# Where VectorE quantises: a weight tile and an activation tile placed elsewhere among the row maxima, and the last tile's rounding on VectorE

## The chip, the cores and the metric

The kernel runs on one core of one Trainium2 chip. The core has five engines that run side by side and signal each other by semaphores: PE (TensorE, matrix products and transposes), DVE (VectorE), ACT (ScalarE), POOL (GpSimd) and SP (SyncE, here a queue of transfers). What is measured is the device time of one execution in microseconds; less is better. The median of three runs of the kernel before is 505.35 us (505.19 to 506.03).

## What is computed

The input is x, of 4 batches, 512 positions and 512 features. Two residual blocks follow each other:

```python
h = layernorm(x)
qkv = h @ w_qkv                       # 16 heads of 32
q, k = rotary(rmsnorm(q)), rotary(rmsnorm(k))
x = x + softmax(causal(q @ k.T / sqrt(32))) @ v @ w_out
h = layernorm(x)
# per block of 128 features: s = max|h| / 448; round(h / s) to fp8 e4m3; times s
x = x + quant_dequant(h) @ quant_dequant(weight).T
```

The weight of the second block is quantised in the same way, in blocks of 128 along its rows.

## The kernel before

The work is a chain of 16 steps. Step s = 4b + hg handles the head group hg (4 heads) of batch b. All instructions are in an order written by hand, one list for each engine; there is no scheduler, so an instruction waits behind everything that stands ahead of it in its engine's list.

In each step PE does two phases.

- The first phase is the scores phase. PE computes the projections q, k, v for step s + 2 in 16 products (lines 479 to 481, three matmuls each, as float32 is split in a high and a low part). Between them stand 11 score units for step s (line 509), the transposes of q and k of step s + 1 (line 494), and at the end the transpose of the row maxima (line 516). DVE takes a row maximum of every unit (`row_max`, line 1387). There are two banks for the scores, so unit u waits for the row maximum of unit u - 2. The row maxima of units 7 to 10 are over 512 columns.
- The second phase is the attention phase. PE recomputes the scores transposed (lines 528, 533), ACT takes the exponentials (line 1059), and PE multiplies them with v and sums them (line 553). Between these stand other products: the output projection of the batch before (lines 568 to 572), transposes, or the second feed-forward block of the batch before (lines 587 to 602).

The feed-forward block of batch b - 1 lies in steps 6 and 7, 10 and 11, and 13, two tiles of 128 positions in each. For every tile DVE quantises in six pieces (`ffn_quant`, k = 0 to 5): block maximum (line 1414), scale (1416), reciprocal (1418), product (1420), exponent bits (1423), step (1425). POOL then rounds by adding and subtracting the step (`round_fp8`, lines 1817 and 1820). After that POOL works on rotary and the norm of the heads of step s + 2: cosine part (line 1802), sine part (line 333), power (line 1793, 5.4 us), product (line 1810). DVE adds the two parts (`rotated`, line 1369) as soon as the sine part is there. At the end of the step DVE adds the products to the residual (`ffn_sum`, line 1454). PE begins the next step only when these sums are done (`step_start`, waits on `s_acc`).

The feed-forward weight has four tiles, quantised once, wholly on DVE (`wffn_scale`, `wffn_round`, nine pieces). PE transposes tile 2 in step 4 and tile 3 in step 5, in both at the beginning of the attention phase. Step 5 also begins only when DVE has added the first two tiles of the output projection (`out_sum`, line 1461, semaphore `s_x1`).

In the last batch the tiles are handled one by one (`late_...`): DVE finds the scales, ACT scales (line 1138), DVE computes the steps, POOL rounds in three instructions (`late_round`, lines 1903 to 1907), PE transposes, ACT copies the high part (line 1143), DVE forms the low part (`late_x_lo`, line 1720), PE multiplies (line 419), and DVE adds (`late_sum`, line 1725). The work items are w = 0 to 5.

Of the kernel before, what the change touches and what calls it, by code (L numbers as in the profile page):

```python
# [7 lines left out]
ALU = mybir.AluOpType  # L8
# [7 lines left out]
P = 128  # L16
# [4 lines left out]
G = D // P  # L21
# [61 lines left out]
def build_program(nc, x, w_qkv, w_out, q_gamma, k_gamma, w_ffn, rope, out):  # L83
    with ExitStack() as ctx:
# [1247 lines left out]
        def _(dve):  # L1332
# [103 lines left out]
            def ffn_shift(p):  # L1436
                dve.wait_ge(s_frs, p + 1)
                dve.scalar_tensor_tensor(out=f_nm[:], in0=f_mv[:, :, 0], scalar=-1.0, in1=f_rs[:],
                                         op0=ALU.mult, op1=ALU.mult).then_inc(s_fnm, 1)

            def ffn_quant(p, t, k):
                if k == 0:
                    dve.wait_ge(s_h2, TT * p + t + 1)
                val, step = quant_bufs(t)
                quantise(k, val, scl[:, t, :], s_q[t], QC * p, val, step)
# [17 lines left out]
            def ffn_stats(p, t):  # L1463
                dve.wait_ge(s_x1, TT * p + t + 1)
                dve.bn_stats(f_st[:, t, :], x1[:, t, :]).then_inc(s_fst, 1)

            def wffn_scale(t):
                dve.wait_ge(s_wffn_ld, 16 * TT)
                for k in range(QC_V - 1):
                    quantise(k, wffn_stage[t], scl[:, 0, :], s_wq, (QC + 1) * t)  # L1470

            def wffn_round(t):
                at = (QC + 1) * t
                quantise(QC_V - 1, wffn_stage[t], scl[:, 0, :], s_wq, at)
                dve.wait_ge(s_wq, at + QC_V)
                dve.tensor_tensor(y[:], y[:], mag[:], ALU.add).then_inc(s_wq, 1)
                dve.wait_ge(s_wq, at + QC_V + 1)
                dve.tensor_tensor(y[:], y[:], mag[:], ALU.subtract).then_inc(s_wq, 1)
                dve.wait_ge(s_wq, at + QC)
                dve.tensor_tensor(wffn_stage[t].rearrange("p (g n) -> p g n", g=G), y[:].rearrange("p (g n) -> p g n", g=G),  # L1480
                                  scl[:, 0, :].unsqueeze(2).to_broadcast([P, G, P]), ALU.mult).then_inc(s_wq, 1)
                dve.wait_ge(s_wq, at + QC + 1)

            def wffn_split(t):
                dve.wait_ge(s_wffn_hi, t + 1)
# [44 lines left out]
            def body(b, first, last):  # L1530
                for hg in range(FIRST_STEPS if first else 0, G):
                    s = 4 * b + hg
                    more2 = not (last and hg >= 2)
                    if last and hg == 2:
                        return
                    half = hg - ffn_from(last)
                    quant = [2 * half, 2 * half + 1] if half in (0, 1) and not first else []
                    for u in range(NS):
                        row_max(s, hg, u)
                        if u == 5 and not (last and hg == 3):  # L1540
                            qk_lo(s + 1)
                        if half == 0 and u == 0 and not first:
                            ffn_shift(b - 1)
                        if quant and 1 <= u <= QC_V:
                            ffn_quant(b - 1, quant[0], u - 1)
                        if quant and u > QC_V:
                            ffn_quant(b - 1, quant[1], u - QC_V - 1)
                    if hg == 0 and not last:
                        ln_stats(b + 1)
                    if quant:  # L1550
                        for k in range(NS - 1 - QC_V, QC_V):
                            ffn_quant(b - 1, quant[1], k)
                    if hg > 0 and more2:
                        square_sums(s + 2)
                    for k in range(4):
                        normalise(s - 1, k)
                    if hg == 0 and more2:
                        square_sums(s + 2)
                    if s in WFFN_AT:
                        wffn_split(WFFN_AT[s])  # L1560
                    if hg == 0 and not last:
                        ln_shift(b + 1)
                    if s == 4:
                        wffn_scale(3)
                    if s in (3, 4):
                        wffn_round(s - 1)
                    if first and hg == 3:
                        for g in range(G):
                            dve.wait_ge(s_wout_hi, g + 1)
                            dve.tensor_tensor(wout_lo[:, g], xh[:, g], f(wout_hi[:, g]), ALU.subtract).then_inc(s_wout_lo, 1)  # L1570
                    if quant:
                        ffn_sum(b - 1, quant[0])
                    if more2:
                        rotated(s + 2)
                    if hg == 0 and not first:
                        for t in range(TT) if last else (0, 1):
                            out_sum(b - 1, t)
                            ffn_stats(b - 1, t)
                        if last:
                            ffn_moments(b - 1)  # L1580
                    if hg == 1:
                        if not first and not last:
                            for t in (2, 3):
                                out_sum(b - 1, t)
                                ffn_stats(b - 1, t)
                            ffn_moments(b - 1)
                        if not last:
                            h_lo(b + 1, range(TT))
                    if quant:
                        ffn_sum(b - 1, quant[1])  # L1590
# [120 lines left out]
            def late_steps(w):  # L1711
                dve.wait_ge(s_z[w], 7)
                dve.tensor_scalar(late_step[w].bitcast(I32), late_val[w].bitcast(I32), EXPONENT_BITS, None,
                                  ALU.bitwise_and).then_inc(s_z[w], 1)
                dve.wait_ge(s_z[w], 8)
                dve.tensor_scalar(late_step[w], late_step[w], FP8_MIN_NORMAL, ROUND_4BIT, ALU.max, ALU.mult).then_inc(s_z[w], 1)

            def late_x_lo(w):
                dve.wait_ge(s_xhi, w + 1)
                dve.tensor_tensor(hT_lo[:, LATE[w]].rearrange("p g n -> p (g n)"), late_bank[w][:],  # L1720
                                  f(hT_hi[:, LATE[w]]).rearrange("p g n -> p (g n)"), ALU.subtract).then_inc(s_xlo, 1)

            def late_sum(w):
                dve.wait_ge(s_lff, w + 1)
                dve.tensor_tensor(x1[:, LATE[w], :], late_bank[w][:], x1[:, LATE[w], :], ALU.add).then_inc(s_fin, 1)
# [53 lines left out]
            late_x_lo(3)  # L1779
            late_block_scales(5)  # L1780
            late_steps(5)
            late_sum(2)
            late_x_lo(4)
            late_x_lo(5)
            late_sum(3)
            late_sum(4)
# [4 lines left out]
        def _(pool):  # L1791
# [127 lines left out]
            late_round(3)  # L1919
            last_power(3)  # L1920
            late_round(4)
            late_round(5)


_NAMES = ["L0_attn_x", "L0_attn_w_qkv", "L0_attn_w_out", "L0_attn_q_gamma", "L0_attn_k_gamma", "L0_ffn_weight"]
# [16 lines left out]
```

## Time and profile before

| quantity | value |
|---|---|
| median of three runs | 505.35 us |
| the profiled execution's own time | 507.57 us |
| its span | 505.8 us |
| granted TensorE clock, mean | 0.993 |
| PE busy | 465.9 us (92%) |
| DVE busy | 396.7 us (78%) |
| POOL busy | 279.6 us (55%) |
| ACT busy | 228.0 us (45%) |
| chain that ended last: PE, DVE, POOL | 62%, 22%, 5% |

The span is the time from the first to the last recorded instruction. Busy shares are averages over steps with different limits, so they don't say which engine is waited for in a step. For that one reads the order in time, where each instruction shows its start, its duration and, in square brackets, how long its engine had been idle and for whom it had waited.

### The profile page before, as it was taken

To read this page: it belongs to the slowest core of one execution; us is meant where nothing else is said; L and a number is where in the kernel's file an instruction comes from. 1 tells how busy PE (TensorE), PEld (TensorE's weight loads), DVE (VectorE), ACT (ScalarE), POOL (GpSimd) and SP (SyncE) were. 2 spreads that over 40 slices of the span, in tenths; PEclk is the share of its full clock that TensorE was granted. 3 is DMA by queue.
4 is the path that set the end of the run, shared out by engine and by line. 5 is a ranking of instruction groups with operands and counts; after the bars stand their busy time and mean duration, and the time that the engine had idled before them with its cause. 6 is when DMAs were issued, how large, how long until landed. Compare 5 with 4: busy or idle time off the path is not lost.

```text
span 505.8 us, 9106 instructions
## 1 busy us (share of the span) xinstructions
PE 465.9 (92%) x3268; PEld 345.5 (68%) x3268; DVE 396.7 (78%) x1029; ACT 228.0 (45%) x477; POOL 279.6 (55%) x197
## 2 busy tenths in 40 slices
PE   0998898999997999898999999898999989899997
PEld 0997666667674967566585968576686855558765
DVE  4899788876899668888886768878865788875783
ACT  2733366455536236353535445353534336254440
POOL 5277807592828083593928382684927268231362
PEclk9999999999999899999999999999999999999999
DMA  8806314423443130403473130403352040602002
GB/s 232 278 23 154 76 33 104 137 64 76 135 96 113 38 90 6 101 23 84 116 225 80 47 80 18 105 6 85 125 153 59 10 101 17 167 22 106 1 1 83
DMA packets 31901, 43.90 MB, mean 87 GB/s; under 512 B 7408, under 2 KB 12400, under 8 KB 31856
## 3 DMA queue, kind: packets, MB, share of 16 engines
q1 hardware_dynamic: 26048, 36.36, 26.7%
q10 hardware_dynamic: 5808, 6.95, 5.0%
q8 instruction: 26, 0.43, 0.4%
q14 instruction: 19, 0.16, 0.1%
HBM read 13.80 MB, written 4.19 MB: 36 GB/s over the span
## 4 chain that ended last, share of the span: by engine, by line
PE 62%; DVE 22%; POOL 5%; issue 4%; ACT 3%; DMA 2%; SPq 0%; ACTq 0%; POOLq 0%; DVEq 0%
PE sp L509 7%; PE pv L553 6%; PE gp L479 6%; PE tp L533 6%; DVE sp L1387 5%; PE dn L553 5%; PE gp L480 5%; PE gp L481 5%; PE tp L528 3%; PE tp L494 2%; ACT prob L1059 1%; DVE qkT_lo L1376 1%; DMA xh<-in_L_attn_x 1%; PE sp L568 1%; PE sp L572 1%
## 5 line engine op out<-in xcount | busy, mean ns | idle before, releaser
L1387 DVE CUSTOM_DVE_ANT_0 sp<-sp,mask_q 128x128 f32<-128x128 f32 (+3 forms) x256 | 121.4, 511 | 37.2 <-PE sp L509 35.7
L1059 ACT ACTIVATE prob<-tp 128x512 f32<-128x512 f32 x150 | 87.6, 600 | 60.7 <-PE tp L533 59.5
L479 PE MATMUL gp<-wqkv_hi,hT_hi 128*128 128x384 f32 x248 | 88.6, 357 | 5.1 <-DVE x L1461 3.0
L1793 POOL TENSOR_TENSOR ss<-ss,half_neg 128x32 f32<-128x32 f32 (+1 forms) x17 | 87.7, 5156 | 2.0 <-DVE ss L1630 1.7
L480 PE MATMUL gp<-wqkv_lo,hT_hi 128*128 128x384 f32 x248 | 84.7, 341 | 0.0
L481 PE MATMUL gp<-wqkv_hi,hT_lo 128*128 128x384 f32 x248 | 84.1, 339 | 0.0
L509 PE MATMUL sp<-k_stack,q_stack 96*128 96x128 f32 (+3 forms) x256 | 75.8, 352 | 8.1 <-DVE rowmax L1387 7.5
L1802 POOL TENSOR_TENSOR rot<-qk,rope_c 128x512 f32<-128x512 f32 x30 | 39.0, 1323 | 65.1 <-ACT qk L1034 61.2
L533 PE MATMUL tp<-q_stack,k_stack 97*128 97x384 f32 (+2 forms) x240 | 70.7, 361 | 0.0
L1034 ACT COPY qk<-gp 128x256 f32<-128x256 f32 x62 | 23.3, 375 | 87.6 <-PE gp L481 85.4
L509 PEld LDWEIGHTS sp<-k_stack,q_stack 96*128 96x128 f32 x256 | 44.7, 193 | 23.6 <-DVE rowmax L1387 21.8
L479 PEld LDWEIGHTS gp<-wqkv_hi,hT_hi 128*128 128x128 f32 x248 | 47.7, 193 | 14.5 <-issue 12.3
L480 PEld LDWEIGHTS gp<-wqkv_lo,hT_hi 128*128 128x128 f32 x248 | 47.8, 193 | 2.3
L481 PEld LDWEIGHTS gp<-wqkv_hi,hT_lo 128*128 128x128 f32 x248 | 47.3, 191 | 0.0
L333 POOL TENSOR_TENSOR tmp<-qk,rope_s 128x256 f32<-128x256 f32 x56 | 40.5, 755 | 6.6 <-DVE ss L1362 6.6
L528 PEld LDWEIGHTS tp<-ident_bf,mask_q 128*128 128x128 bf16 x150 | 14.4, 96 | 40.2 <-issue 21.7
L528 PE MATMUL tp<-ident_bf,mask_q 128*128 128x256 bf16 (+1 forms) x150 | 39.1, 261 | 2.9 <-ACT prob L1059 1.7
L553 PE MATMUL pv<-prob,v 128*32 128x512 f32 (+3 forms) x480 | 41.3, 439 | 0.0
L553 PE MATMUL dn<-prob,ones 128*32 128x512 f32 (+3 forms) x480 | 40.8, 435 | 0.0
L533 PEld LDWEIGHTS tp<-q_stack,k_stack 97*128 97x128 f32 x240 | 40.0, 197 | 0.1
L1387 DVE DVE_READ_ACCUMULATOR2_ANT rowmax<- 128x1 f32 x256 | 36.2, 141 | 0.1
L1810 POOL TENSOR_TENSOR rot<-rot,ss 128x1024 f32<-128x1024 f32 x15 | 28.9, 1923 | 3.0 <-DVE rot L1369 1.1
(253 smaller groups left out, 880.6 us busy)
## 6 DMA issues: line engine op xcount, KB each, us to landing
q_stack<-qkT_hi SPq DMA_DIRECT2D x128, 64.0 KB, 2.0
k_stack<-qkT_hi SPq DMA_DIRECT2D x100, 64.0 KB, 2.0
q_stack<-qkT_lo SPq DMA_DIRECT2D x64, 64.0 KB, 2.0
out<-x SPq DMA_DIRECT2D x16, 256.0 KB, 2.2
k_stack<-qkT_lo SPq DMA_DIRECT2D x48, 64.0 KB, 2.0
x<-in_L_attn_x SPq DMA_DIRECT2D x3, 1024.0 KB, 5.1
xh<-in_L_attn_x ACTq DMA_DIRECT2D x2, 1024.0 KB, 5.3
k_stack<-qkT_hi ACTq DMA_DIRECT2D x28, 64.0 KB, 2.1
```

What stands on the lines that cost most here:

```text
L333: eng.tensor_tensor(t4[:, :, i, :, h * HALF:(h + 1) * HALF], src, sin, ALU.mult).then_inc(s_sin, 1)
L479: pe.matmul(dst, a_hi[:, i, :], w_hi[:, i], start=(i == 0), stop=False)
L480: pe.matmul(dst, a_hi[:, i, :], w_lo[:, i], start=False, stop=False)
L481: mm = pe.matmul(dst, a_lo[:, i, :], w_hi[:, i], start=False, stop=(i == G - 1))
L509: mm = pe.matmul(bank[:, lo:lo + width], q_st[:, j, t * P:(t + 1) * P], k_st[:, j, 0:width], start=(i == 0), stop=True, skip_group_check=True)
L528: pe.matmul(bank[:].rearrange("p (a n) -> p a n", n=P)[:, 0:(n - 1) * step + 1:step, :], mask_q[:, N - P:N], ident_bf[:].unsqueeze(1).to_b ...
L533: mm = pe.matmul(bank[:, lo:lo + width], k_st[:, j, kt * P:(kt + 1) * P], q_st[:, j, kt * P:N], start=False, stop=True, skip_group_check=True)
L553: mm = pe.matmul(dst[c, kt * P:N], lhs, prob[:, u, lo:lo + N - kt * P], start=(kt == 0), stop=(last_chunk and n == len(by_kt) - 1), skip_g ...
L1059: act.activation(prob[:, v, :], tp[v % 2][:], ACT.Exp, scale=SM_SCALE).then_inc(s_exp, 1)
L1387: ins = dve.tensor_tensor_reduce(out=src, in0=src, in1=mask_q[:, N - w:N], scale=1.0, scalar=NEG, op0=ALU.add, op1=ALU.max, accum_out=m[:, ...
L1793: pool.tensor_tensor(dst, src, half_neg[:].to_broadcast([P, src.shape[-1]]), ALU.pow).then_inc(done, 1)
L1802: pool.tensor_tensor(r[:, :, i], raw[:, :, i], cos, ALU.mult).then_inc(s_cos, 1)
```

## The change

It has three parts.

First, the nine pieces of weight tile 3, which stood in DVE's list in step 4, between the shift of the layer norm and `rotated`, now stand one by one behind the row maxima of units 1 to 9 of step 5. A new helper `wffn_piece(t, k)` issues one piece; tiles 0 to 2 use it too, in their old places.

Second, in the steps with a feed-forward block the six pieces of the second tile all stand behind the last row maximum. Before, pieces 0 to 3 stood behind the row maxima of units 7 to 10, and only 4 and 5 came after.

Third, the last item (w = 5) is rounded by DVE (`last_round`) in place of POOL's `late_round(5)`. In DVE's list `late_x_lo(4)` and `last_round` now stand ahead of `late_sum(2)`.

```diff
+            def wffn_piece(t, k):
+                done, at = s_wq, (QC + 1) * t
+                if k == 0:
+                    dve.wait_ge(s_wffn_ld, 16 * TT)
+                if k < QC_V:
+                    quantise(k, wffn_stage[t], scl[:, 0, :], done, at)
+                elif k < QC:
+                    dve.wait_ge(done, at + k)
+                    dve.tensor_tensor(y[:], y[:], mag[:], ALU.add if k == QC_V else ALU.subtract).then_inc(done, 1)
+                else:
+                    dve.wait_ge(done, at + k)
+                    dve.tensor_tensor(wffn_stage[t].rearrange("p (g n) -> p g n", g=G),
+                                      y[:].rearrange("p (g n) -> p g n", g=G),
+                                      scl[:, 0, :].unsqueeze(2).to_broadcast([P, G, P]), ALU.mult).then_inc(done, 1)
+                    dve.wait_ge(done, at + k + 1)
...
+                        if s == 5 and 1 <= u <= QC + 1:
+                            wffn_piece(3, u - 1)
                         if quant and 1 <= u <= QC_V:
                             ffn_quant(b - 1, quant[0], u - 1)
-                        if quant and u > QC_V:
-                            ffn_quant(b - 1, quant[1], u - QC_V - 1)
                     if hg == 0 and not last:
                         ln_stats(b + 1)
                     if quant:
-                        for k in range(NS - 1 - QC_V, QC_V):
+                        for k in range(QC_V):
                             ffn_quant(b - 1, quant[1], k)
...
-                    if s == 4:
-                        wffn_scale(3)
-                    if s in (3, 4):
-                        wffn_round(s - 1)
+                    if s == 3:
+                        wffn_round(2)
...
+            def last_round():
+                w = len(LATE) - 1
+                dve.wait_ge(s_z[w], 9)
+                dve.tensor_tensor(late_val[w], late_val[w], late_step[w], ALU.add).then_inc(s_z[w], 1)
+                dve.wait_ge(s_z[w], 10)
+                dve.tensor_tensor(late_val[w], late_val[w], late_step[w], ALU.subtract).then_inc(s_z[w], 1)
+                dve.wait_ge(s_z[w], 11)
+                dve.tensor_tensor(late_deq[w].rearrange("p (g n) -> p g n", g=G), ...
...
             late_steps(5)
+            late_x_lo(4)
+            last_round()
             late_sum(2)
-            late_x_lo(4)
             late_x_lo(5)
...
-            late_round(5)
```

DVE's list before, at the end of step 4 (names: q is the buffer in which weight tile 3 lies, x the residual, f_st its statistics):

```order
L1349 SCALAR_TENSOR_TENSOR ln_nm<-ln_mv,ln_rs 128x4
L1414 TENSOR_REDUCE amax<-q 128x4
L1416 TENSOR_SCALAR scl<-amax 128x4
L1418 RECIPROCAL rscl<-scl 128x4
L1420 TENSOR_TENSOR y<-q,rscl 128x512
L1423 TENSOR_SCALAR mag<-y 128x512
L1425 TENSOR_SCALAR mag<-mag 128x512
L1476 TENSOR_TENSOR y<-y,mag 128x512
L1478 TENSOR_TENSOR y<-y,mag 128x512
L1480 TENSOR_TENSOR q<-y,scl 128x512
L1369 TENSOR_TENSOR rot<-rot,tmp 128x1024
L1461 TENSOR_TENSOR x<-gp,x 128x512
```

The same place now:

```order
L1349 SCALAR_TENSOR_TENSOR ln_nm<-ln_mv,ln_rs 128x4
L1369 TENSOR_TENSOR rot<-rot,tmp 128x1024
L1461 TENSOR_TENSOR x<-gp,x 128x512
L1465 BN_STATS f_st<-x 128x6
L1461 TENSOR_TENSOR x<-gp,x 128x512
```

And now, among the last row maxima of step 5 (DVE):

```order
L1425 TENSOR_SCALAR mag<-mag 128x512
L1387 ISA sp,rowmax<-sp,mask_q 128x512
L1387 ISA rowmax 128x1
L1475 TENSOR_TENSOR y<-y,mag 128x512
L1387 ISA sp,rowmax<-sp,mask_q 128x512
L1387 ISA rowmax 128x1
L1475 TENSOR_TENSOR y<-y,mag 128x512
L1387 ISA sp,rowmax<-sp,mask_q 128x512
L1387 ISA rowmax 128x1
L1478 TENSOR_TENSOR q<-y,scl 128x512
```

Nothing stands between the layer norm's shift and `rotated` any more, and three full pieces stand between the last four row maxima of step 5.

DVE's list before, at the end of the scores phase of a step with a feed-forward block (xh holds the second tile):

```order
L1414 TENSOR_REDUCE amax<-xh 128x4
L1387 ISA sp,rowmax<-sp,mask_q 128x512
L1387 ISA rowmax 128x1
L1416 TENSOR_SCALAR scl<-amax 128x4
L1387 ISA sp,rowmax<-sp,mask_q 128x512
L1387 ISA rowmax 128x1
L1418 RECIPROCAL rscl<-scl 128x4
L1387 ISA sp,rowmax<-sp,mask_q 128x512
L1387 ISA rowmax 128x1
L1420 TENSOR_TENSOR xh<-xh,rscl 128x512
L1423 TENSOR_SCALAR xh<-xh 128x512
L1425 TENSOR_SCALAR xh<-xh 128x512
```

The same place now:

```order
L1387 ISA sp,rowmax<-sp,mask_q 128x512
L1387 ISA rowmax 128x1
L1414 TENSOR_REDUCE amax<-xh 128x4
L1416 TENSOR_SCALAR scl<-amax 128x4
L1418 RECIPROCAL rscl<-scl 128x4
L1420 TENSOR_TENSOR xh<-xh,rscl 128x512
L1423 TENSOR_SCALAR xh<-xh 128x512
L1425 TENSOR_SCALAR xh<-xh 128x512
```

Three pieces have moved behind the last row maximum; the fourth stood behind it already.

DVE's list before, at the end of the program (hT_lo is the low part that PE waits for, x the residual):

```order
L1713 TENSOR_SCALAR rot<-rot 128x512
L1716 TENSOR_SCALAR rot<-rot 128x512
L1725 TENSOR_TENSOR x<-gp,x 128x512
L1720 TENSOR_TENSOR hT_lo<-sp,hT_hi 128x512 x2
L1725 TENSOR_TENSOR x<-gp,x 128x512
```

The same place now:

```order
L1718 TENSOR_SCALAR rot<-rot 128x512
L1721 TENSOR_SCALAR rot<-rot 128x512
L1736 TENSOR_TENSOR hT_lo<-sp,hT_hi 128x512
L1726 TENSOR_TENSOR rot<-rot 128x512
L1728 TENSOR_TENSOR rot<-rot 128x512
L1730 TENSOR_TENSOR xh<-rot,scl 128x512
L1741 TENSOR_TENSOR x<-gp,x 128x512
L1736 TENSOR_TENSOR hT_lo<-sp,hT_hi 128x512
L1741 TENSOR_TENSOR x<-gp,x 128x512
```

The low part of item 4 now stands ahead of one sum, and the three rounding instructions of item 5 stand between the two low parts. PE's, ACT's and SP's lists are the same as before; POOL's is three instructions shorter.

## Rows read from the trace of the kernel before

**Rows 1.** Order in time, PE: start us, us, engine, line, operation, [idle before <-releaser]; steps 4, 5.
```profile
159.66 1.06 PE L553 MATMUL dn<-prob,ones 128*32 128x512 f32 x8
163.71 0.66 PE L479 MATMUL gp<-wqkv_hi,hT_hi 128*128 128x384 f32 x1 [2.99 <-DVE x L1461]
...
177.85 0.27 PE L516 MATMUL sp<-ident,rowmax 128*16 128x128 f32 x1
```
**Rows 2.** Order in time, DVE, the tail of step 4.
```profile
154.18 0.67 DVE L1414 TENSOR_REDUCE amax<-q 128x4 f32<-128x512 f32 x1
...
160.42 1.23 DVE L1369 TENSOR_TENSOR rot<-rot,tmp 128x1024 f32<-128x1024 f32 x1
```
**Rows 3.** Order in time, POOL, the sine part in step 4.
```profile
154.19 3.28 POOL L333 TENSOR_TENSOR tmp<-qk,rope_s 128x256 f32<-128x256 f32 x4
```
**Rows 4.** Busy time by stretch: start:end, length, PE, PEld, DVE, ACT, POOL busy, PEclk, DMA share, GB/s.
```profile
44.50:50.00 5.50, 5.19 (x34) 4.98 (x34) 5.40 (x14) 2.78 (x7) 2.99 (x2) 1.00 0.40 93
...
163.70:169.40 5.70, 5.69 (x21) 5.70 (x22) 3.30 (x16) 0.00 (x0) 1.38 (x1) 0.50 0.01 3
```
**Rows 5.** Order in time, PE, step 9: first projection and transpose of the row maxima.
```profile
278.58 0.44 PE L479 MATMUL gp<-wqkv_hi,hT_hi 128*128 128x384 f32 x1
...
290.41 0.27 PE L516 MATMUL sp<-ident,rowmax 128*16 128x128 f32 x1
```
**Rows 6.** Order in time, DVE, step 7: row maxima 7 and on, second tile's pieces 1, 3.
```profile
233.19 0.69 DVE L1387 CUSTOM_DVE_ANT_0 sp<-sp,mask_q 128x512 f32<-128x512 f32 x1
...
235.00 1.02 DVE L1416 TENSOR_SCALAR scl<-amax 128x4 f32<-128x4 f32 x1
...
237.22 0.68 DVE L1420 TENSOR_TENSOR xh<-xh,rscl 128x512 f32<-128x512 f32 x1
```
**Rows 7.** Order in time, PE, steps 7 and 8.
```profile
223.45 0.42 PE L479 MATMUL gp<-wqkv_hi,hT_hi 128*128 128x384 f32 x1
...
237.42 0.28 PE L516 MATMUL sp<-ident,rowmax 128*16 128x128 f32 x1 [0.67 <-DVE rowmax L1387]
...
251.69 0.41 PE L479 MATMUL gp<-wqkv_hi,hT_hi 128*128 128x384 f32 x1
```
**Rows 8.** Order in time, DVE, step 9: row maximum of unit 7.
```profile
287.30 0.73 DVE L1387 CUSTOM_DVE_ANT_0 sp<-sp,mask_q 128x512 f32<-128x512 f32 x1
```
**Rows 9.** Order in time, POOL, step 7: rounding of both tiles, power.
```profile
234.72 1.28 POOL L1820 TENSOR_TENSOR q<-y,mag 128x512 bf16<-128x512 f32 x1
238.91 1.28 POOL L1817 TENSOR_TENSOR xh<-xh 128x512 f32<-128x512 f32 x1 [2.91 <-DVE xh L1425]
...
246.78 5.43 POOL L1793 TENSOR_TENSOR ss<-ss,half_neg 128x32 f32<-128x32 f32 x1
```
**Rows 10.** Order in time, DVE, step 7: the rotary sum and the last feed-forward sums.
```profile
247.10 1.22 DVE L1369 TENSOR_TENSOR rot<-rot,tmp 128x1024 f32<-128x1024 f32 x1
...
249.94 1.61 DVE L1454 SCALAR_TENSOR_TENSOR x<-gp,scl,x 128x512 f32<-128x512 f32 x2
```
**Rows 11.** Order in time, DVE, step 14: a block maximum and the scale behind it.
```profile
439.06 0.68 DVE L1704 TENSOR_REDUCE ss<-xh 128x4 f32<-128x512 f32 x1
439.77 0.17 DVE L1707 TENSOR_SCALAR scl<-ss 128x4 f32<-128x4 f32 x1
```
**Rows 12.** Order in time, PE, the longest wait after the start that kept the clock.
```profile
44.55 1.09 PE L494 MATMUL tp<-ident,rot 128*128 128x128 f32 x8 [1.19 <-POOL rot L1810]
```
**Rows 13.** Order in time, DVE, first instruction that waits for POOL in step 14.
```profile
427.50 0.69 DVE L1704 TENSOR_REDUCE ss<-y 128x4 f32<-128x512 f32 x1 [0.66 <-POOL rot L1810]
```
**Rows 14.** Order in time, ACT, DVE, PE, the last two items.
```profile
492.78 0.59 ACT L1143 CAST hT_hi<-sp 128x512 fp32r<-128x512 f32 x1 [0.32 <-PE sp L758]
...
493.90 0.68 DVE L1720 TENSOR_TENSOR hT_lo<-sp,hT_hi 128x512 fp32r<-128x512 f32 x1
...
494.63 0.50 PE L419 MATMUL sp<-wffn_hi,hT_hi 128*128 128x512 f32 x1 [0.50 <-DVE hT_lo L1720]
...
497.54 0.60 PE L758 MATMUL sp<-ident,xh 128*128 128x128 f32 x4
```

More of the change, by code:

```diff
@@ L1465, in ffn_stats @@
                 dve.bn_stats(f_st[:, t, :], x1[:, t, :]).then_inc(s_fst, 1)
+            def wffn_piece(t, k):
[13 more added lines that the diff above has]
+                    dve.wait_ge(done, at + k + 1)
             def wffn_scale(t):
-                dve.wait_ge(s_wffn_ld, 16 * TT)
                 for k in range(QC_V - 1):
-                    quantise(k, wffn_stage[t], scl[:, 0, :], s_wq, (QC + 1) * t)
+                    wffn_piece(t, k)
             def wffn_round(t):
[L1473 to L1482, printed above, removed]
+                for k in range(QC_V - 1, QC + 1):
+                    wffn_piece(t, k)
             def wffn_split(t):
@@ L1716, in late_steps @@
                 dve.tensor_scalar(late_step[w], late_step[w], FP8_MIN_NORMAL, ROUND_4BIT, ALU.max, ALU.mult).then_inc(s_z[w], 1)
+            def last_round():
[5 more added lines that the diff above has]
+                dve.wait_ge(s_z[w], 11)
+                dve.tensor_tensor(late_deq[w].rearrange("p (g n) -> p g n", g=G),
+                                  late_val[w].rearrange("p (g n) -> p g n", g=G),
+                                  late_scale(w).unsqueeze(2).to_broadcast([P, G, P]), ALU.mult).then_inc(s_z[w], 1)
             def late_x_lo(w):
```

## The prediction

> **What bounds the kernel now.** The chain that ended last lies 62% on PE, 22% on DVE and 5% on POOL, so I looked for the places where PE waits, in the waits grouped by releaser and then in order of time. The first thing the reader is to see is one long wait: PE ends step 4 with a row at 159.66, idles 2.99 us for a residual sum of DVE (`s_x1`), and begins step 5 at 163.71 [rows 1]. In that time DVE quantises weight tile 3, from 154.18 until `rotated` at 160.42 [rows 2], though PE needs the tile only in the attention phase of step 5. Second, the busy time by stretch shows what that wait does to PE's clock: from 163.7 to 169.4 the granted clock is 0.50, the 1.2 GHz level [rows 4]. Step 9 has the same work in its scores phase and no such wait: from the first projection to the transpose of the row maxima it takes 290.41 - 278.58 = 11.83 us [rows 5], step 5 takes 177.85 - 163.71 = 14.14 us [rows 1]. So the low clock cost 2.31 us.
>
> Third, the five steps with a feed-forward block (6, 7, 10, 11, 13) are bound by DVE at the end of the scores phase. In step 7 PE waits 0.67 us for the last row maximum and transposes at 237.42, which is 13.97 us after the start of the step [rows 7]. The steps after them begin when DVE's last sums end: 249.94 + 1.61 = 251.55, and PE goes on at 251.69 [rows 7, 10]. PE's row there shows no wait of its own, so PE and DVE arrive about together. POOL decides when DVE may do the rotary sum: its sine part ends where its power begins, at 246.78, and DVE's sum starts at 247.10 [rows 9, 10]. That is 0.3 us of slack, and the number on which the second part of the change rests.
>
> **First part: weight tile 3.** Nine pieces leave the tail of step 4, 160.42 - 154.18 = 6.24 us of DVE [rows 2]. What is late next? `rotated` needs POOL's sine part, which ends at 154.19 + 3.28 = 157.47 [rows 3]. From the start of `rotated` to PE's start before were 163.71 - 160.42 = 3.29 us [rows 1, 2]; from 157.5 this gives 160.8. PE itself is done at 159.66 + 1.06, less some overlap, so about 160.7 [rows 1]. Step 5 then starts at 160.7, 3.0 us earlier, and PE has no gap, so the clock stays at the upper level (2.4 GHz) and the 2.31 us go too.
>
> Against this stand nine pieces among the row maxima. In step 7 the same first six pieces stand behind units 1 to 6, and the row maximum of unit 7 starts 233.19 - 223.45 = 9.74 us after the step's start [rows 6, 7]. In step 5 it will be the same. From there on three pieces follow units 7, 8 and 9. Row maximum, block maximum and row maximum take 235.00 - 233.19 = 1.81 us, 0.60 each [rows 6]; a two-input piece over 512 columns is like these, 0.61. Step 7 has 0.60 + 0.94 + 0.09 = 1.63 us of pieces there (the middle one 1.02 with its overlap [rows 6]), step 5 will have 3 x 0.61 = 1.83, so its transpose of the row maxima comes 13.97 + 0.20 = 14.2 us after the start. The stage is as long as before (14.14), only for another reason: DVE instead of the clock. The transpose moves from 177.85 to 160.7 + 14.2 = 174.9, and the term is 3.0 us. The bounds are 5.3 us if the pieces cost nothing (11.83 as in step 9), and 0.7 us if the clock stays low in spite of the missing wait (14.2 + 2.3). I take 3.0. PE's transpose of tile 3 comes after all this and waits for nothing; the residual tiles of `out_sum` are loaded long before.
>
> **Second part: the second tile.** The three pieces ahead of the last row maximum are 1.63 us (above). Without them PE's own pace is the limit: in step 9 the stretch from the row maximum of unit 7 to the transpose is 290.41 - 287.30 = 3.11 us [rows 5, 8], here it was 237.42 - 233.19 = 4.23 [rows 6, 7]. So the transpose comes 1.1 to 1.6 us earlier; I take 1.25. Nearly all of PE's and DVE's attention phase follows by that much, except what waits for POOL.
>
> POOL rounds the second tile when all six pieces are done. Before, DVE issued piece 3 at 237.22 and POOL started at 238.91: 1.69 us for pieces 3 to 5 [rows 6, 9]. Now the block maximum starts where piece 3 did, behind the last row maximum, 1.3 us earlier with the transpose, and pieces 0 to 2 come first: 0.71 from a block maximum to the scale behind it [rows 11], and 0.2 each for scale and reciprocal (0.17 for such a row [rows 11]), 1.1 together. POOL starts 1.3 - 1.1 = 0.2 us earlier than before. Its chain (rounding, cosine, sine) is otherwise unchanged. So DVE's rotary sum can start at 246.78 + 0.05 - 0.2 = 246.63, against 247.10 before: 0.48 us earlier, though DVE itself would be ready 1.25 earlier. DVE's last sums and the start of the next step follow it. The term is 0.48 for each of steps 6, 7, 10 and 11, 1.9 us. PE gains 0.8 us more in each of them and gives it back in a wait at the next start.
>
> Step 13 is different. In step 14 DVE waits for POOL's product (0.66 us) at once [rows 13], so only POOL's own shift counts: 0.2 us. Sum 2.1 us. Bounds: 1.25 in each of five steps (6.3 us) if POOL did not limit; and below nothing, next.
>
> One price hangs on a mechanism. The scale over 128x4 elements took 1.02 us at 235.00 and ended at 236.02, just as POOL's rounding of the first tile did (234.72 + 1.28 = 236.00) [rows 6, 9]; behind a block maximum with POOL idle it took 0.17 [rows 11]. In its new place POOL idles, its first tile being long rounded. So I take 0.17. Would the scale keep its 1.02, the second tile would be 0.85 late against my sum, and each of the five steps lose 0.85, 4.3 us together. The Trainium skill (SBUF — State Buffer, section "Who interferes with whom") says that a DVE instruction in a two-port mode, or one with two SBUF inputs, and a GpSimd instruction shut each other out for their whole length. By that rule the scale costs 0.17 in its new place and the sum below stands; by the row of 1.02 alone it would be 4.3 us less. The rule also speaks against moving two-input additions to DVE wherever POOL works, but in step 5 and at the end POOL is idle there.
>
> **Third part: the last item.** ACT's high part of item 4 is ready at 492.78 + 0.59 = 493.37; DVE's low part starts at 493.90 behind a sum, and PE, which waits 0.50 us for it, starts at 494.63 [rows 14]. Now it stands ahead of the sum and starts at 493.40, so PE starts at 494.14, as soon as it is free: 0.5 us. The next transpose comes 2.91 us later (497.54 - 494.63 [rows 14]), at 497.05. By then DVE has rounded: three instructions of 0.7 us behind 494.0 end at 496.1, 0.9 us of cover. If each took the 1.28 us of a POOL row [rows 9], they would end at 497.9 and the term would be lost (-0.3). The sum of item 2 comes 2.8 us later and only its store waits for it. The term is 0.5 us.
>
> **The sum.** 3.0 + 2.1 + 0.5 = 5.6 us. Against the profiled execution: span 505.8 to 500.2, its own time 507.57 to 502.0. The median of the runs shown, 505.35, lies 2.2 us under that time; less 5.6 it gives 499.8 us.
>
> **The rivals.** (a) The clock falls at the new waits: slower than before. PE will idle before steps 7, 8, 11 and 12, 1.25 - 0.48 and the 0.14 of the handover, 0.9 us, up to 1.3 if the transpose gains 1.6. A wait of 2.99 us was followed by the 0.50 clock [rows 1, 4]; one of 1.19 us was not (1.00 from 44.5 to 50.0 [rows 4, 12]). If it fell, each of the four would cost 2.3 us, 9.2 together, net 3.6 us slower: 509.0 us. It decides from a wait somewhere above 1.19 us on, and in at least three of the four places. (b) The second tile comes late at POOL by 0.85 (the scale as above, or pieces that wait for each other longer): 5.6 - 4.3, 504.1 us. For it speaks that six dependent pieces now follow each other, against it the 0.17. (c) POOL doesn't hold DVE: 1.25 in five steps instead of 2.1 in all, 5.6 + 4.2, 495.6 us; the slack of 0.3 us speaks against it. (d) The first part does half of what it says: the clock stays low in step 5, 502.1 us; or the pieces slip into DVE's waits, 497.5. In step 7 six of them don't, so little speaks for the latter.
>
> **How the numbers follow.** My forecast, all three parts with their own ranges (gain 4.2 to 6.6, so 498.8 to 501.2): 0.70. (a) 0.06. (b) 0.09. (c) 0.03. (d) 0.07 and 0.03. A remainder of 0.02 for no change, from losses in step 14 and on that I don't see. The range goes from 498.3 to 502.6, which takes in the forecast and the low clock of (d), and leaves out (a), (c) and most of (b). What a measurement here can tell from no change is about 0.2%, 1 us. Faster 0.92, same 0.02, slower 0.06.
>
> **What would show it.** In the profile after: step 5 starts near 160.7 with no long wait and a clock of 1.00 behind it; its transpose of the row maxima follows 14.2 us later, released by DVE. In steps 6, 7, 10, 11 the wait of 0.67 before the transpose of the row maxima is gone, the transpose comes about 12.7 us after the start, and a new wait of 0.9 us for DVE's sum stands before steps 7, 8, 11 and 12, with a clock of 1.00 behind it. The second tile's scale takes 0.17, POOL starts on it about 15.3 us after the step's start (15.46 before), and DVE's rotary sum starts at the end of the sine part. At the end the low part of item 4 stands 0.5 us nearer and PE doesn't wait for item 5's rounding. I am wrong if the clock falls at the new waits, if POOL starts later on the second tile, or if step 5's stage is much longer than 14.2 us.

## The result: 2.9 us faster, half of the forecast

The changed kernel takes 503.89 us (median of nine runs, 503.18 to 504.76). Nine runs of the kernel before, the three shown ahead and six beside the new ones, have a median of 506.47 us (505.19 to 509.2). The ratio is 0.9943, a gain of 2.9 us, with a 95% interval of 0.9923 to 0.9962, 1.9 to 3.9 us; the two medians lie 2.6 apart. Forecast were 499.8 us, a gain of 5.6, with a range of 498.3 to 502.6; the measured time lies outside it. The forecast was counted from the median of three runs, 505.35, and nine have 506.47; counted from that, 5.6 us less are 500.9, which is still 3.0 below what was measured.

The profiled executions differ by more: 507.57 against 503.89 us in their own time, 505.8 against 502.1 us in the span. The page after reads:

```profile
span 502.1 us, 9107 instructions
PE 463.1 (92%) x3268; PEld 343.3 (68%) x3268; DVE 400.8 (80%) x1032; ACT 227.9 (45%) x477; POOL 275.1 (55%) x194
...
PE 55%; DVE 27%; issue 7%; POOL 5%; ACT 4%; DMA 1%; ACTq 1%; SPq 0%; DVEq 0%; POOLq 0%
```

PE's busy time fell by 2.8 us although its list of instructions is the same. The matmuls of step 5 that ran at the low clock before are part of that, but the sum isn't a measure of them: in the profile of the first part alone the clock is full too, and PE's busy time is 465.0 us. DVE's share of the chain rose from 22% to 27%.

**Step 5** in the order of time, PE of the changed kernel (columns as in rows 1):

```profile
160.00 1.06 PE L553 MATMUL dn<-prob,ones 128*32 128x512 f32 x8
160.99 0.44 PE L479 MATMUL gp<-wqkv_hi,hT_hi 128*128 128x384 f32 x1
```

and the stretch of its scores phase (columns as in rows 4):

```profile
161.00:175.00 14.00, 12.57 (x73) 10.84 (x69) 12.22 (x43) 5.33 (x12) 3.61 (x2) 1.00 0.24 57
```

The wait of 2.99 us [rows 1] is gone and the clock is 1.00, against 0.50 before [rows 4]. The price of the pieces is seen on DVE in the same kernel:

```profile
170.77 0.69 DVE L1387 CUSTOM_DVE_ANT_0 sp<-sp,mask_q 128x512 f32<-128x512 f32 x1
...
171.38 0.69 DVE L1475 TENSOR_TENSOR y<-y,mag 128x512 f32<-128x512 f32 x1
171.98 0.69 DVE L1387 CUSTOM_DVE_ANT_0 sp<-sp,mask_q 128x512 f32<-128x512 f32 x1
...
173.81 0.69 DVE L1478 TENSOR_TENSOR q<-y,scl 128x512 f32<-128x512 f32 x1
174.53 0.70 DVE L1387 CUSTOM_DVE_ANT_0 sp<-sp,mask_q 128x512 f32<-128x512 f32 x1
```

Each piece adds 0.61 us between two row maxima, and the last row maximum starts 0.72 behind its piece, as `wffn_piece` ends with a wait for the piece itself. The transpose of the row maxima stands at 175.34, 14.35 us after the start of the step (forecast 14.2).

**Steps 6 and 7.** In step 6 the transpose of the row maxima comes 30.03 us after that of step 5 (205.37 - 175.34). The same kernel part with the old order takes 31.30 (209.15 - 177.85 in the trace of before). That is 1.27 us less, as forecast (1.25). But from there to the transpose of step 7 it is only 0.2 us less than before (28.06 for 28.27), though step 7 wins the same 1.25 inside: nearly all that step 6 won is given back behind its transpose. PE of the changed kernel shows where:

```profile
213.80 0.39 PE L587 MATMUL gp<-ident_bf,q 128*128 128x128 bf16 x4 [0.69 <-DVE x L1454]
...
220.73 0.42 PE L479 MATMUL gp<-wqkv_hi,hT_hi 128*128 128x384 f32 x1 [0.34 <-DVE x L1454]
```

There are two new waits for DVE's sums, one ahead of the transposes of the second rounded tile, one at the start of step 7. DVE's rows say what delays the sums:

```profile
208.06 1.22 DVE L1362 TENSOR_REDUCE ss<-tmp 128x32 f32<-128x1024 f32 x1 [0.18 <-ACT tmp L1039]
209.31 1.30 DVE L1364 TENSOR_SCALAR ss<-ss 128x32 f32<-128x32 f32 x1
210.53 0.70 DVE L1397 STREAM_TRANSPOSE att<-dn 128x512 f32<-128x512 f32 x1
...
216.15 1.22 DVE L1369 TENSOR_TENSOR rot<-rot,tmp 128x1024 f32<-128x1024 f32 x1
```

and POOL's beside them:

```profile
207.95 1.27 POOL L1834 TENSOR_TENSOR xh<-xh 128x512 f32<-128x512 f32 x1 [2.74 <-DVE xh L1425]
209.30 1.28 POOL L1837 TENSOR_TENSOR q<-xh 128x512 bf16<-128x512 f32 x1
...
213.03 2.81 POOL L333 TENSOR_TENSOR tmp<-qk,rope_s 128x256 f32<-128x256 f32 x4
215.80 5.43 POOL L1810 TENSOR_TENSOR ss<-ss,half_neg 128x32 f32<-128x32 f32 x1
```

The scaling of the mean squares, an instruction over 128x32 elements that takes 0.18 us at its shortest, begins 0.01 us behind POOL's second rounding instruction and ends with it: 209.31 + 1.30 = 210.61, 209.30 + 1.28 = 210.58. Everything on DVE from there to the last sum follows without a pause. In the trace of before the same pair stands at

```profile
212.01 1.28 POOL L1820 TENSOR_TENSOR q<-xh 128x512 bf16<-128x512 f32 x1
```

```profile
213.09 0.23 DVE L1364 TENSOR_SCALAR ss<-ss 128x32 f32<-128x32 f32 x1
```

(ends 213.29 and 213.32). So before, too, DVE's chain went on when POOL's rounding ended, only that DVE came there just as it ended: the wait was 0.05 us (0.23 for 0.18) and could hardly be seen in the duration. A DVE that arrives 1.25 us earlier gets no further by it.

In step 7 the changed kernel loses 0.35 us more. DVE pauses between two sums; the row names DVE's own sum ahead of it, but that one had ended 0.45 us before:

```profile
246.53 0.75 DVE L1454 SCALAR_TENSOR_TENSOR x<-sp,scl,x 128x512 f32<-128x512 f32 x1 [0.46 <-DVE x L1454]
```

The same pause of 0.46 us stands there in the profile of the first part alone, and not in that of the second part alone. Its cause is open. With it the stretch from step 5's transpose to step 14's is 0.63 us shorter than before (260.17 for 260.80).

**The end.** PE, the products of item 4: the wait of 0.50 us [rows 14] is gone, and from the transpose of the row maxima of step 15 to the end of the span the kernel is 0.5 us shorter.

```profile
490.95 0.50 PE L419 MATMUL sp<-wffn_hi,hT_hi 128*128 128x512 f32 x1
...
493.85 0.60 PE L758 MATMUL sp<-ident,xh 128*128 128x128 f32 x4
```

### The profile page after: what moved, and what is told of

Its sections match the earlier page's. It is cut to its first block, busy times and chain, and to the rows that moved or that the text cites. A ratio compares the mean times of both kernels' runs of the same rounds, so it can differ in the third digit from the quotient of the medians.

```text
span 502.1 us, 9107 instructions
## 1 busy us (share of the span) xinstructions
PE 463.1 (92%) x3268; PEld 343.3 (68%) x3268; DVE 400.8 (80%) x1032; ACT 227.9 (45%) x477; POOL 275.1 (55%) x194
## 4 chain that ended last, share of the span: by engine, by line
PE 55%; DVE 27%; issue 7%; POOL 5%; ACT 4%; DMA 1%; ACTq 1%; SPq 0%; DVEq 0%; POOLq 0%
PE sp L509 7%; PE gp L479 6%; PE gp L480 5%; PE gp L481 5%; DVE x L1454 4%; PE pv L553 4%; PE tp L533 4%; DVE sp L1387 4%; PE dn L553 3%; PE tp L528 2%; PE tp L494 2%; DVE y L1475 2%; DVE ss L1362 2%; DVE qkT_lo L1376 2%; DVE rot L1369 1%
## 5 line engine op out<-in xcount | busy, mean ns | idle before, releaser
L509 PEld LDWEIGHTS sp<-k_stack,q_stack 96*128 96x128 f32 x256 | 43.5, 189 | 23.2 <-DVE rowmax L1387 20.9
```

The costliest lines, as they stand in the source:

```text
L509: mm = pe.matmul(bank[:, lo:lo + width], q_st[:, j, t * P:(t + 1) * P], k_st[:, j, 0:width], start=(i == 0), stop=True, skip_group_check=True)
```

## Experiments: each part alone, and the clock

Two questions were open: why the timed gain is smaller than that of the profiles, and what takes back the gain of the second part. Four kernels ran beside 35 runs of the kernel before.

**The first part alone.** From the kernel before, only these edits:

```diff
+                        if s == 5 and 1 <= u <= QC + 1:
+                            wffn_piece(3, u - 1)
...
-                    if s == 4:
-                        wffn_scale(3)
-                    if s in (3, 4):
-                        wffn_round(s - 1)
+                    if s == 3:
+                        wffn_round(2)
```

> The kernel before with the first part alone (weight tile 3's pieces behind row maxima 1 to 9 of step 5). Theory P (the prediction's account): the wait of 2.99 us and the clock loss of 2.31 us go, pieces cost 2.4 us, net 3.0 us in every run, ratio 0.994. Theory V (the low clock in step 5 is not in every execution of the kernel before): where the clock was full before, only 3.0 - 2.5 = 0.5 us is left, so the median gain is between 0.5 and 3 us, and the runs of before scatter more than those of this kernel. In the profile both expect step 5 to start near 160.7 (plus what the start of the program shifts) and its transpose of the row maxima 14.35 us later, as in the changed kernel.

Measured: 505.96 against 507.17 us, ratio 0.9974 (0.9953 to 0.9994), a gain of 1.3 us. In its profile step 5 starts at 161.82 in a program that had begun 1.1 us late, and the transpose follows at 176.16, 14.3 us later. The account of the prediction (0.994) lies below the interval; the gain is in the range of theory V. Each timed run comes with its span and its mean granted clock, and they bear V out:

| 35 runs of before | runs | median span | spans |
|---|---|---|---|
| clock 0.992 or 0.993 | 16 | 506.65 | 506.0 to 508.2 |
| clock 0.996 or 0.997 | 13 | 504.4 | 504.2 to 506.2 |
| clock 1.000 | 6 | 504.05 | 503.9 to 505.2 |

The profiled execution of before had 0.993, with the clock at 0.50 in step 5 [rows 4]. Of the 12 runs with the first part alone 11 had a clock of 0.999 or 1.000, and of the changed kernel's nine runs all had. So the low clock in step 5 comes in about half of the executions of the kernel before. It costs 2.3 us against the middle row (506.65 - 504.4) and 2.6 against the last. Beside the second set of experiments a clock of 0.993 stood in 6 of 16 runs of before. The middle row is not a full clock either: by its mean it is a fall about half as long, and where it lies in those 13 runs no trace shows.

At one and the same clock the first part wins nothing that can be seen: its 11 runs at the full clock have a median of 505.92 us, the six of before 505.86.

**The second part alone.**

```diff
-                        if quant and u > QC_V:
-                            ffn_quant(b - 1, quant[1], u - QC_V - 1)
...
-                        for k in range(NS - 1 - QC_V, QC_V):
+                        for k in range(QC_V):
                             ffn_quant(b - 1, quant[1], k)
```

> The kernel before with the second part alone (the second tile's pieces behind the last row maximum). The prediction's account (0.3 us of slack at the rotary sum): each of steps 6, 7, 10, 11 shortens by 0.48 us. Theory L (DVE's chain is held by the 128x32 scaling of the mean squares, which waits until POOL's second rounding instruction of the second tile ends): each step shortens only by what POOL's rounding moves, 0.2 us, 1.0 us in all with step 13, ratio 0.998; that scaling lasts 1.30 us in these steps against 0.23 before, and a wait of 0.7 us for DVE's sum stands before the transposes of the second rounded tile.

Measured: 505.89 us, ratio 0.9974 (0.9948 to 1.0). The interval is too wide to tell 1.0 from 2.1 us. Runs of the same clock don't settle it either: at the full clock the medians differ by 1.9 us (5 runs against 6), at the low one by 1.2 (7 against 16). So the profile has to decide. From step 5's to step 14's transpose of the row maxima it is 0.97 us shorter than before, with 1.27 won inside each of the steps and about 1.1 given back behind it. DVE's scaling is the row that theory L asks for:

```profile
209.31 1.31 DVE L1364 TENSOR_SCALAR ss<-ss 128x32 f32<-128x32 f32 x1
```

Steps 6 and 7 together are 0.39 us shorter, steps 10 and 11 are 0.40 and step 13 is 0.19, that is 0.2 us in each, as theory L says, and the prediction's account falls. This profile gave an answer to the other question too, unasked. Weight tile 3 is in its old place here, PE waits for it as before, and yet the clock did not fall:

```profile
163.53 0.41 PE L479 MATMUL gp<-wqkv_hi,hT_hi 128*128 128x384 f32 x1 [2.99 <-DVE x L1461]
```

```profile
160.50:163.50 3.00, 0.04 (x4) 0.00 (x0) 2.93 (x5) 2.61 (x4) 2.86 (x2) 1.00 0.00 0
163.50:169.20 5.70, 5.67 (x37) 5.37 (x38) 3.79 (x19) 1.61 (x4) 1.40 (x1) 1.00 0.01 3
```

In the timed runs of this kernel the clock was 0.992 or 0.993 in 7 of 12, so it is this execution that had none of it. The wait is 2.99 us long as in [rows 1], the clock is 1.00 in and behind it, and the transpose of the row maxima comes 11.8 us after the start of the step, as in step 9 [rows 5]. The first part would win 30.35 - 29.90 = 0.45 us here (from step 4's transpose to step 5's, this profile's 175.33 - 144.98 against 175.34 - 145.44 of the changed kernel), not 2.80 as against the profile of before (177.85 - 145.15 = 32.70).

**The third part alone.**

```diff
             late_steps(5)
+            late_x_lo(4)
+            last_round()
             late_sum(2)
-            late_x_lo(4)
             late_x_lo(5)
...
-            late_round(5)
```

> The kernel before with the third part alone (the last item rounded by DVE). 0.5 us less, ratio 0.999, from PE's wait of 0.50 us before the products of item 4; rounding on DVE takes 0.7 us an instruction. The rival, in which the rounding becomes what PE waits for, expects a wait before the last transpose and no gain.

Measured: 507.85 us, ratio 0.9998 (0.9974 to 1.0022). Half a microsecond is below what these runs can tell, the more so as 8 of the 12 had the low clock (0.992 or 0.993), against 16 of 35. The profile shows the mechanism: this program began 0.3 us later and is 0.63 us behind the kernel before at the last transpose of the row maxima, but only 0.1 us behind at the end, so the part wins 0.5 us. PE doesn't wait for item 4's low part. Rounding costs 0.7 us an instruction on DVE:

```profile
494.60 0.68 DVE L1721 TENSOR_TENSOR rot<-rot 128x512 f32<-128x512 f32 x1
495.32 0.69 DVE L1723 TENSOR_TENSOR rot<-rot 128x512 f32<-128x512 f32 x1
496.04 0.69 DVE L1725 TENSOR_TENSOR xh<-rot,scl 128x512 f32<-128x512 f32 x1
```

**The wait filled with products.** To the kernel before, ahead of the wait for the residual sums:

```diff
+                if s == 5:
+                    keep_warm(slot[2], 12)
                 if hg == 1 and not first:
                     pe.wait_ge(s_x1, TT * b if last else TT * (b - 1) + 2)
```

> The kernel before with 12 extra products of PE (128x128 by 512 columns, their result unused) in the wait before step 5; all other work is the same. If the low clock in step 5 comes from the wait and costs 2.3 us, the granted clock stays at 1.00, step 5 still starts near 163.7 and its transpose of the row maxima comes 11.8 us later in place of 14.14, so the profile is 2.3 us shorter. By theory V the median of the timed runs falls by less than 2.3 us, and their scatter becomes smaller than that of the kernel before. If the clock had nothing to do with the wait, no change.

PE of this kernel (lines are two higher behind the edit), and the stretch behind the wait:

```profile
160.71 3.02 PE L427 MATMUL sp<-wqkv_hi 128*128 128x512 f32 x12
163.57 0.34 PE L481 MATMUL gp<-wqkv_hi,hT_hi 128*128 128x384 f32 x1
...
175.29 0.27 PE L518 MATMUL sp<-ident,rowmax 128*16 128x128 f32 x1
```

```profile
164.00:176.00 12.00, 12.00 (x72) 10.98 (x70) 9.04 (x34) 2.97 (x9) 1.79 (x1) 1.00 0.21 50
```

The step starts nearly as late as before, the clock is 1.00, and the transpose comes at 175.29 in place of 177.85, 11.7 us after the start. The span is 503.4 us. Timed: 505.82 us (one of its 12 runs took 2497.61 and is left out), ratio 0.9962 (0.9941 to 0.9984), a gain of 1.9 us (0.8 to 3.0) without any change of the work. 9 of the 12 runs had a full clock; in three it was lower (0.950, 0.996, 0.997), at spans of 505.8 to 506.1. A mean clock of 0.993 or less stood in one of 12, for 16 of 35, so the fall is rarer with the wait filled. No trace shows where the clock fell in those three, so it stays open whether it was in step 5.

## Experiments: what holds DVE behind POOL

If the small scaling is what ties DVE to POOL, it need only stand elsewhere. POOL's power needs it only after the sine part. Four kernels ran beside 16 runs of the kernel before.

**The scaling later.** `square_sums` is parted into the reduction and `mean_squares`, the scaling:

```diff
                     if quant:
                         ffn_sum(b - 1, quant[0])
+                        mean_squares(s + 2)
                     if more2:
                         rotated(s + 2)
```

> The changed kernel, and in the steps with a feed-forward block the scaling of the mean squares (128x32) stands behind the first tile's sums, just ahead of the rotary sum, in place of directly behind its reduction. Theory L (this small instruction waits for POOL's second rounding instruction and holds all of DVE behind it): the softmax normalisation follows the reduction at once, 1.2 us earlier than in the changed kernel; PE's wait of 0.69 us before the transposes of the second rounded tile goes; the rotary sum is then held by POOL's sine part and starts 0.28 us earlier, so each of steps 6, 7, 10, 11 is 0.28 us shorter, 1.1 us in all: span 501.0 against 502.1. If instead that instruction was late for its own input, nothing moves.

DVE, step 6:

```profile
207.59 1.22 DVE L1362 TENSOR_REDUCE ss<-tmp 128x32 f32<-128x1024 f32 x1 [0.20 <-ACT tmp L1039]
208.72 0.71 DVE L1401 STREAM_TRANSPOSE att<-dn 128x512 f32<-128x512 f32 x1
...
214.35 0.38 DVE L1368 TENSOR_SCALAR ss<-ss 128x32 f32<-128x32 f32 x1
215.41 1.25 DVE L1373 TENSOR_TENSOR rot<-rot,tmp 128x1024 f32<-128x1024 f32 x1 [0.69 <-POOL tmp L333]
```

The transpose follows the reduction by 1.13 us in place of 2.47, the rotary sum now waits 0.69 us for POOL's sine part, and from step 6's to step 7's transpose of the row maxima it takes 27.84 us (28.06 in the changed kernel, 28.27 before). Span 500.7 us, timed 503.19 us, ratio 0.9927 (0.9899 to 0.9956). Each of the four steps is 0.22 us shorter, for 0.28 expected; of the 1.4 us in the span 0.9 come from the steps, and 0.4 from a program that had begun earlier. The slack of 0.3 us at the rotary sum, on which the prediction rested, is real, but it is the second limit and not the first.

**The rotary sum last.** In addition:

```diff
-                    if more2:
+                    if more2 and not quant:
                         rotated(s + 2)
...
                     if quant:
                         ffn_sum(b - 1, quant[1])
+                        rotated(s + 2)
```

> As the kernel with the later scaling, and in those steps the rotary sum stands behind the second tile's sums, so that these no longer wait for POOL's sine part. Theory L with POOL's sine part as the second limit: the sums end with PE's products, step 7 starts 1.0 us earlier relative to step 6's transpose of the row maxima than in the changed kernel, the same for steps 8, 11, 12: 4 us in all, span 498.1. POOL's product of the rotated q and k still finds its sum ready (it ends about 1 us ahead of POOL's power). If the start of the next step is held by PE itself or by something else, the gain stops at that of the kernel with the later scaling.

DVE, step 6: the sums of the second tile now wait for PE, and PE starts step 7 without a wait.

```profile
216.15 1.63 DVE L1458 SCALAR_TENSOR_TENSOR x<-sp,scl,x 128x512 f32<-128x512 f32 x2 [0.88 <-PE sp L602]
217.89 1.60 DVE L1458 SCALAR_TENSOR_TENSOR x<-gp,scl,x 128x512 f32<-128x512 f32 x2
219.41 1.21 DVE L1373 TENSOR_TENSOR rot<-rot,tmp 128x1024 f32<-128x1024 f32 x1
```

```profile
218.59 1.06 PE L553 MATMUL dn<-prob,ones 128*32 128x512 f32 x8
219.64 0.41 PE L479 MATMUL gp<-wqkv_hi,hT_hi 128*128 128x384 f32 x1
```

Step 6 to step 7 takes 26.9 us. Span 498.0 us (expected 498.1), timed 499.70 us in four runs, ratio 0.9872 (0.9824 to 0.9919).

**The last pieces of the weight tile behind the last row maximum.**

```diff
-                        if s == 5 and 1 <= u <= QC + 1:
+                        if s == 5 and 1 <= u <= QC_V:
                             wffn_piece(3, u - 1)
...
+                    if s == 5:
+                        for k in range(QC_V, QC + 1):
+                            wffn_piece(3, k)
```

> The changed kernel, with the last three pieces of weight tile 3 (add, subtract, scale) behind step 5's last row maximum in place of behind those of units 7, 8, 9; DVE idles 2.8 us there in the changed kernel. The three pieces between the last row maxima cost 1.6 us of step 5: its transpose of the row maxima comes 12.7 us after its start in place of 14.35, and PE's transposes of the tile, 3.5 us later, still find it ready. Span 500.5 against 502.1. The rival: the tile comes too late and PE waits, with no gain.

```profile
172.69 0.70 DVE L1387 CUSTOM_DVE_ANT_0 sp<-sp,mask_q 128x512 f32<-128x512 f32 x1
...
173.31 1.41 DVE L1475 TENSOR_TENSOR y<-y,mag 128x512 f32<-128x512 f32 x2
174.76 0.69 DVE L1478 TENSOR_TENSOR q<-y,scl 128x512 f32<-128x512 f32 x1
176.31 1.22 DVE L1362 TENSOR_REDUCE ss<-tmp 128x32 f32<-128x1024 f32 x1 [0.86 <-ACT tmp L1039]
```

DVE does the three pieces in a time in which it would wait for ACT anyway, and still waits 0.86 us. The transpose of the row maxima comes 12.7 us after the start of the step (173.55 - 160.84), as expected, and the stretch from step 4's to it is 1.63 us shorter than in the changed kernel. Span 500.2 us (expected 500.5), timed 502.11 us, ratio 0.9912 (0.9886 to 0.9939). Its profiled execution had a mean clock of 0.997, and shows what such a fall can be. Step 14 holds it (columns as in rows 4):

```profile
422.50:425.00 2.50, 2.50 (x11) 2.31 (x11) 2.43 (x10) 1.31 (x5) 0.91 (x1) 0.50 0.03 7
```

The waits of PE in the ten microseconds ahead of it are 1.07, 0.31 and 0.30 us long. From step 13's transpose to step 14's it takes 29.34 us, 0.24 more than in the changed kernel.

**All together.**

> The changed kernel with all three: later scaling, rotary sum last, last three pieces of the weight tile behind the last row maximum. The gains add up: 4.0 + 1.6 = 5.6 us under the changed kernel, span 496.5, and a ratio to the kernel before near 0.983. If the two share a limit, less.

Span 496.8 us in a program that had begun 1.5 us late, timed 498.23 us in four runs (497.37 to 499.09), ratio 0.9831 (0.9794 to 0.9869). This is 8.6 us less than the kernel before by the ratio, 8.2 between the medians, and the fastest version here.

## Why the prediction missed

*Step 5's new order: right.* The wait of 2.99 us goes, the step starts when PE is ready, and the stage takes 14.35 us for 14.2. DVE bounds it instead of the clock. Against the profile of before the term is 2.80 us, for 3.0.

*"The clock stays at the upper level and the 2.31 us go too": wrong for the timed runs.* This is the larger failure. The profiled execution had the low clock; about half of the others had not. Against an execution without it, the first part wins 0.45 us up to step 5's transpose, since DVE's pieces take back what the wait gave, and 0.35 of that goes in the pause in step 7. The sum was then set against the median of 505.35 us, and the prediction itself noted that this lay 2.2 us under the profiled time, without asking why. The difference is about the price of the low clock [rows 1, 5]: 2.31 us. Less 1.8 us, by which own time and span differ (507.57 and 505.8), the three runs shown had spans of about 503.4 to 504.2. Their clocks are not on record, but no run of the table with the low clock has a span under 506.0, so in all likelihood the 2.31 us could not be taken off them again.

*The second tile inside the step: right.* The transpose of the row maxima comes 1.27 us earlier for 1.25, the scale takes 0.17, POOL starts on the tile 0.2 us earlier as worked out (15.29 us after the start of step 7 for 15.46).

*"DVE's rotary sum can start 0.48 us earlier": wrong.* The term was 1.9 us for steps 6, 7, 10 and 11. With the second part alone it measured 0.2 us for each of them, 0.8 together, and the part as a whole gives 0.97 for 2.1; in the changed kernel, with the pause in step 7, it is 0.63. The step that failed is the sentence that DVE itself would be ready 1.25 us earlier. It took the only tie between POOL and DVE to be the sine part, where a semaphore stands. The other tie has none: the 128x32 scaling waits out POOL's rounding instruction. The same effect had been read correctly 6 us earlier in the step, on the block scale of 1.02 us, and its rule was cited there. The Trainium skill (SBUF — State Buffer, section "Who interferes with whom") has it that, where DVE is in a two-port mode, the first of the two engines gets the shared pair of ports for its whole instruction. The trace agrees: the scaling takes 1.30 us where POOL's instruction began 0.01 us ahead of it, and 0.18 where POOL had been idle (at 81.39 us in the trace of before). The prediction asked what happens to the instructions that the change moves, and not which other instructions of the kind slide under POOL's when DVE comes earlier.

*The last item: right*, 0.5 us, on the profile alone.

*The rivals.* (a) did not come: the new waits are 0.3 to 0.7 us long and the clock behind them is 1.00. They are shorter than the 0.9 forecast because PE waits earlier in the step already. But its condition, a single wait somewhere above 1.19 us, doesn't fit what the runs show: 2.99 us were not always followed by a fall, and in step 14 of the kernel with the last pieces behind the last row maximum the clock fell with no wait above 1.07 us near. (b), (c) did not come. (d) didn't come as it stands; what was in doubt was not the clock after the change but the clock before.

*The sum with the terms as measured:* between the two profiled executions 2.80 + 0.63 + 0.5 = 3.9 us, less 0.3 by which the changed program had begun later; the spans differ by 3.7. Against an execution of before at the full clock the same terms give 0.45 + 0.63 + 0.5 = 1.6 us. With about half of the runs of before at each clock, an estimate from the other runs of it, that is 2.8 us, and 2.9 (1.9 to 3.9) were measured.

## What to carry to other kernels

Before a profile's number is subtracted from a median, compare the profiled execution's own time with that median; a difference of a few tenths of a per cent may be the very effect that is being priced. When an engine gets ahead of its partner, look at all of its small instructions that will now fall under the partner's long ones, not only at those behind a semaphore. Work without an early reader belongs behind the last instruction that others wait for, as the second tile and then the last three pieces of the weight tile did, and not between such instructions, where each piece costs its full 0.61 us.

## What was not expected of the hardware

The same wait of 2.99 us, at the same place of the same program order, was followed by a clock of 0.50 in some executions and of 1.00 in others: 16 of 35 and 6 of 16 runs of the kernel before had a mean clock of 0.994 or less, and so had 15 of the 24 runs of the two kernels that keep this wait, the second and the third part alone. Of the 46 timed runs of the kernels in which the first part takes the wait away one had it. With PE kept busy in the wait the clock still fell somewhere in 3 of 12 runs. What decides between the two was not tried. A timed comparison of such kernels therefore scatters (505.73 to 509.97 us in 35 runs, of which the clock is 2.3 us) and needs either many runs or a comparison of profiles at the same clock.

An instruction over 128x32 elements can take from 0.18 to 1.31 us by where it falls, and in the unchanged kernel the tie was hidden: it lasted 0.23 us, and yet a DVE that came a microsecond earlier would have gone on at the same time. A duration close to the usual one is no proof that nothing holds the instruction; that its end, 213.32, falls on the end of POOL's, 213.29, was the sign.
